# Queries and keys of an attention block projected two batches ahead, with two DMA queues for the first batch's strips

## The diff under test

The queries and keys of batch 1 are projected at the start, right behind those of batch 0, into PSUM banks of their own; those of batches 2 and 3 in units 5 and 6 of the batch two ahead of them (before: units 0 and 1 of the batch one ahead). The transposes of the layer norms of batches 2 and 3 go to units 0 and 2 of batch 0. The products that make the rows of the modulation (`rows_by_batch`) come behind the scores of unit 1, and their copies (`rows_out`) behind that unit's largest scores; before, both stood ahead of unit 0. For batch 0, ScalarE's queue issues the transfers of the keys and SyncE's those of the queries; for the other batches SyncE issues both. The semaphores of the spills are split into one set for queries and one for keys. On SyncE's queue the first load of shared weights and the zeroing of the slots move behind the strips of batch 1 and later ones.

```diff
--- before.py
+++ after.py
@@ -264,7 +264,7 @@
         s_proj = sem("s_proj")
         s_chi = sem("s_chi")
         s_clo = sem("s_clo")
-        s_spill = [sem(f"s_spill{j}") for j in range(HALVES)]
+        s_spill = [[sem(f"s_spill{n}{j}") for j in range(HALVES)] for n in "qk"]
         s_strip = [sem(f"s_strip{j}") for j in range(HALVES)]
         s_wrs = sem("s_wrs")
         s_lgt = sem("s_lgt")
@@ -369,32 +369,30 @@
         def blocks_of(tile, odd):
             return tile[:, 0:WIDE[odd] // P, :]
 
+        def spill(queue, qk, b, m):
+
+            queue.wait_ge(s_clo, 4 * b + 2 * qk + m + 1)
+            dram = (q_dram, k_dram)[qk][b, m]
+            for at, part in enumerate((c_hi[qk], c_lo[qk], c_hi[qk])[0:2 + qk]):
+                queue.dma_start(dram[:, at, :, :], part[:, m, :].bitcast(fp32)).then_inc(s_spill[qk][2 * b + m], 16)
+
+        def strips(queue, qk, b, m):
+
+            half = 2 * b + m
+            queue.wait_ge(s_spill[qk][half], 16 * (2 + qk))
+            if half >= HR:
+                queue.wait_ge(s_s, QP * (half - HR + 1))
+            rows_of = (q_dram, k_dram)[qk][b, m].rearrange("(a i) u d n -> i (u d) a n", i=2)
+            for i in range(2):
+                for part in range(2):
+                    at = slice(2 * STR * i + STR * part, 2 * STR * i + STR * part + STR)
+                    first = D * part * qk
+                    queue.dma_start(st[qk][at, half % HR, :, :], rows_of[i, first:first + STR]).then_inc(s_strip[half], 16)
+
         @block.sync
         def _(sp):
             def load_x(b):
                 sp.dma_start(x_sb[:, TB * b:TB * b + TB, :], x_tiles[:, TB * b:TB * b + TB, :]).then_inc(s_xload[b], 16)
-
-            def spill(qk, b, m):
-
-                sp.wait_ge(s_clo, 4 * b + 2 * qk + m + 1)
-                dram = (q_dram, k_dram)[qk][b, m]
-                for at, part in enumerate((c_hi[qk], c_lo[qk], c_hi[qk])[0:2 + qk]):
-                    sp.dma_start(dram[:, at, :, :], part[:, m, :].bitcast(fp32)).then_inc(s_spill[2 * b + m], 16)
-
-            def strips(b, m):
-
-                half = 2 * b + m
-                sp.wait_ge(s_spill[half], 16 * 5)
-                if half >= HR:
-                    sp.wait_ge(s_s, QP * (half - HR + 1))
-                for i in range(2):
-                    for part in range(2):
-                        at = slice(2 * STR * i + STR * part, 2 * STR * i + STR * part + STR)
-                        sp.dma_start(st[0][at, half % HR, :, :],
-                                     q_dram[b, m].rearrange("(a i) u d n -> i (u d) a n", i=2)[i]).then_inc(s_strip[half], 16)
-                        sp.dma_start(st[1][at, half % HR, :, :],
-                                     k_dram[b, m].rearrange("(a i) u d n -> i (u d) a n", i=2)[i, D * part:D * part + STR]
-                                     ).then_inc(s_strip[half], 16)
 
             load_x(0)
             load_x(1)
@@ -413,22 +411,30 @@
             slots_by_block = slots_x.rearrange("(r p) c -> p r c", p=P)
             slots_by_pair = slots_x[0:PAIRS * SW, :].rearrange("(r t p) c -> p r t c", p=P, t=TB)
             part = PAIRS // G
-            for b in range(B):
+            def zero_slots(b):
+                for t in range(TB):
+                    sp.dma_start(slots_by_pair[:, b * part:(b + 1) * part, t, :],
+                                 zeros[:, t:t + 1, :].to_broadcast([P, part, XW])).then_inc(s_zero, 16)
+
+            for m in range(2):
+                spill(sp, 0, 0, m)
+            for m in range(2):
+                strips(sp, 0, 0, m)
+            for b in range(1, B):
                 for qk in range(2):
                     for m in range(2):
-                        spill(qk, b, m)
+                        spill(sp, qk, b, m)
                 for m in range(2):
-                    strips(b, m)
-                if b == 0:
+                    for qk in range(2):
+                        strips(sp, qk, b, m)
+                if b == 1:
                     sp.wait_ge(s_zeros, 4)
-                if b == 1:
                     sp.wait_ge(s_wqks, 2)
                     sp.wait_ge(s_modp, 1)
                     sp.wait_ge(s_wos, 2)
                     load_shared(sp, 0)
-                for t in range(TB):
-                    sp.dma_start(slots_by_pair[:, b * part:(b + 1) * part, t, :],
-                                 zeros[:, t:t + 1, :].to_broadcast([P, part, XW])).then_inc(s_zero, 16)
+                zero_slots(b - 1)
+            zero_slots(B - 1)
             sp.dma_start(slots_by_block[:, PAIRS * TB:BLOCKS, :],
                          zeros[:, 0:1, :].to_broadcast([P, SINGLES, XW])).then_inc(s_zero, 16)
             sp.dma_start(acc[T:T + TB * P, :].rearrange("(t p) c -> p t c", p=P), zeros[:, :, 0:C]).then_inc(s_zero, 16)
@@ -738,7 +744,7 @@
 
 
 
-        FIRST_BANKS, TASK_BANK = (5, 4), 7
+        FIRST_BANKS, TASK_BANK = ((5, 4), (3, 6)), 7
 
         def weights_of(qk, k):
 
@@ -748,13 +754,13 @@
         def parts_of(tile, qk, k):
             return tile[:, qk, k, :].rearrange("p (g r d) -> p g r d", g=G, d=D)
 
-        QK_BANK = lambda qk, b: TASK_BANK if b else FIRST_BANKS[qk]
+        QK_BANK = lambda qk, b: TASK_BANK if b >= 2 else FIRST_BANKS[b][qk]
         V_BANK = lambda b: TASK_BANK if b else 2
 
         TASKS = {U: (kind, U // NP + step) for U in range(UNITS)
-                 for slot, kind, step, first, end in ((0, "q", 1, 0, B - 1), (1, "k", 1, 0, B - 1), (2, "ln", 2, 0, 1),
-                                                      (2, "oc", -1, 1, B), (3, "v", 1, 0, B - 1), (4, "ln", 3, 0, 1),
-                                                      (4, "po", -1, 1, B), (7, "ch", -1, 1, B))
+                 for slot, kind, step, first, end in ((0, "ln", 2, 0, 1), (2, "ln", 3, 0, 1), (2, "oc", -1, 1, B),
+                                                      (3, "v", 1, 0, B - 1), (4, "po", -1, 1, B), (5, "q", 2, 0, B - 2),
+                                                      (6, "k", 2, 0, B - 2), (7, "ch", -1, 1, B))
                  if U % NP == slot and first <= U // NP < end}
 
         @block.tensor
@@ -776,7 +782,6 @@
             def rows_by_batch():
 
                 pe.wait_ge(s_wmod[1], 16)
-                pe.wait_ge(s_hful, KC * 2)
                 for i, m in enumerate((GA, GB, SB, CB)):
                     cols = slice((m - GA) * C, (m - GA + 1) * C)
                     last = products(pe, ps[0:B, 6 + i // 2, (i % 2) * C:(i % 2 + 1) * C],
@@ -862,13 +867,14 @@
 
             def bank_free(kind, b):
 
-                before_task = {("q", 1): (s_gstep, 3), ("q", 2): (s_hful, 4 * KC), ("q", 3): (s_h2l, 1), ("ln", 2): (s_clo, 8),
-                               ("ln", 3): (s_v, 2), ("v", 1): (s_hful, 3 * KC)}.get((kind, b))
-                if before_task is None:
-                    before_task = {"k": (s_clo, 4 * b + 2), "oc": (s_clo, 4 * (b + 3)) if b < B - 2 else (s_h2l, b),
-                                   "v": (s_otl, b - 1), "po": (s_v, b + 3) if b < B - 2 else (s_otl, b + 1),
-                                   "ch": (s_yg, b + 1)}[kind]
-                pe.wait_ge(*before_task)
+                previous = {"q": (s_v, b), "k": (s_clo, 4 * b + 2), "v": (s_hful, KC * B) if b == 1 else (s_otl, b - 1),
+                            "oc": (s_h2l, b) if b else (s_clo, 4 * (B - 1)), "po": (s_v, min(b + 3, B)), "ch": (s_yg, b + 1),
+                            "ln": (s_gstep, 3) if b == 2 else (s_hful, KC * b)}[kind]
+                if kind == "q" and b == B - 1:
+                    previous = (s_yg, b - 2)
+                if kind == "ch" and b == 0:
+                    previous = (s_clo, 4 * B)
+                pe.wait_ge(*previous)
 
             def task(kind, b):
                 bank_free(kind, b)
@@ -891,12 +897,16 @@
             project(1, 0)
             pe.wait_ge(s_wvs, 2)
             value_products(0)
-            rows_by_batch()
+            project(0, 1)
+            project(1, 1)
             pe.wait_ge(s_maskr, 2)
             for U in range(3):
                 if U == 1:
+                    pe.wait_ge(s_clo, 4 * 2)
                     pe.wait_ge(s_v, 1)
                 scores(U)
+                if U == 1:
+                    rows_by_batch()
             transposes(0)
             for U in range(UNITS):
                 if U + 3 < UNITS:
@@ -1073,7 +1083,7 @@
                 act.wait_ge(s_proj, 2 * b + qk + 1)
                 if b:
                     for m in range(2):
-                        act.wait_ge(s_spill[2 * b - 2 + m], 16 * 5)
+                        act.wait_ge(s_spill[qk][2 * b - 2 + m], 16 * (2 + qk))
                 for m in range(2):
                     last = act.activation(c_hi[qk][:, m, :], ps[:, QK_BANK(qk, b), m * N:(m + 1) * N], ACT.Identity,
                                           bias=bqk_sb[:, qk, m:m + 1])
@@ -1122,6 +1132,12 @@
             act.wait_ge(s_bk, 4)
             for qk in range(2):
                 heads_high(qk, 0)
```

(11 more changed lines are left out.)

## The program it belongs to

```python
mod = (_silu(L0_c) @ L0_wmod).reshape(L0_c.shape[0], 6, 1, -1)
sa, ca, ga, sb, cb, gb = (mod[:, 0], mod[:, 1], mod[:, 2], mod[:, 3], mod[:, 4], mod[:, 5])
ga = (2 * (ga >= 0) - 1) * jnp.maximum(jnp.abs(ga), 0.25)
gb = (2 * (gb >= 0) - 1) * jnp.maximum(jnp.abs(gb), 0.25)
h = _layernorm(x, axis=-1) * (1 + ca) + sa
# attention of h
q = (h @ Wq.T + bq).reshape(B, N, H, D).transpose(0, 2, 1, 3)     # k, v likewise
scores = jnp.einsum('bhqd,bhkd->bhqk', q, k) * SCALE
attn = jax.nn.softmax(jnp.where(mask[None, None], NEG_INF, scores), axis=-1)
out = jnp.einsum('bhqk,bhkd->bhqd', attn, v).transpose(0, 2, 1, 3).reshape(B, N, C)
x = x + ga * (out @ Wo.T + bo)
h = _layernorm(x, axis=-1) * (1 + cb) + sb
x = x + gb * ffn(h)                                               # router, 8 experts, 2 shared
```

## Where the time went without the edit

| | |
|---|---|
| median of three runs | 438.92 us |
| the profiled execution | 441.51 us |
| its span | 439.8 us |
| TensorE busy (matmul) | 373.4 us, 85% |
| VectorE busy | 286.3 us, 65% |
| ScalarE busy | 227.4 us, 52% |
| GpSimd busy | 108.2 us, 25% |
| mean granted TensorE clock | 0.925 |

### Profiler output for the unedited kernel

How to read it: one execution, slowest core, us unless ns; L and a number is a source line. 1 busy time by engine, 2 the same in 40 slices (tenths; PEclk the granted TensorE clock), 3 DMA queues, 4 the chain that set the end, 5 groups by cost and what they waited for, 6 DMA issues and landing times.

```text
span 439.8 us, 8152 instructions
## 1 busy us (share of the span) xinstructions
PE 373.4 (85%) x2744; PEld 323.6 (74%) x2744; DVE 286.3 (65%) x643; ACT 227.4 (52%) x520; POOL 108.2 (25%) x124
## 2 busy tenths in 40 slices
PE   4625875997978979999989988999999999999950
PEld 4513753774755658888868878999999999999950
DVE  4813581664766894625696356788888888888830
ACT  1611562672763864237422345666666676676620
POOL 4120332000000010000007525033334343434332
PEclk9985795996997988999999989999999999999995
DMA  7367379467179006997607241732323232423262
GB/s 272 149 191 167 74 264 261 147 185 164 43 192 237 1 0 264 364 355 285 264 0 260 79 78 42 115 60 48 60 48 60 48 61 49 69 48 72 33 148 24
DMA packets 36353, 58.03 MB, mean 132 GB/s; under 512 B 6516, under 2 KB 32372, under 8 KB 34904
## 3 DMA queue, kind: packets, MB, share of 16 engines
q1 hardware_dynamic: 29080, 45.85, 33.4%
q0 software_dynamic: 6832, 11.33, 13.8%
q10 hardware_dynamic: 416, 0.53, 0.3%
HBM read 41.87 MB, written 16.87 MB: 134 GB/s over the span
## 4 chain that ended last, share of the span: by engine, by line
PE 53%; DVE 13%; DMA 12%; ACT 7%; issue 5%; POOL 4%; SPq 4%; POOLq 0%; ACTq 0%; DVEq 0%
PE ps L668 40%; DMA k_dram<-c_hik 4%; DMA st_k<-k_dram 4%; POOL slots_x L576 3%; PE ps L837 3%; PE ps L853 3%; PE ps L819 2%; PE ps L824 2%; DVE w_lo L1593 2%; DMA wqk_raw<-in_wqk 2%; ACT w_hi L1212 2%; DVE nmax L1300 2%; SPq L393 1%; DMA slots_x<-x_all,slot_i 1%; SPq L395 1%
## 5 line engine op out<-in xcount | busy, mean ns | idle before, releaser
L1593 DVE TENSOR_TENSOR w_lo<-w_raw,w_hi 128x768 fp32r<-128x768 f32 x72 | 68.9, 957 | 10.8 <-ACT w_hi L1212 7.8
L1212 ACT ACTIVATE w_hi<-w_raw 128x768 fp32r x72 | 60.3, 837 | 0.0
L594 POOL DMA_INDIRECT acc<-y_out,of_slot x23 | 36.7, 1595 | 93.3 <-DVE y_out L1606 90.9
L1300 DVE TENSOR_REDUCE nmax<-ps 128x2 f32<-128x256 f32 x64 | 32.5, 549 | 36.5 <-PE ps L824 36.4
L1087 ACT ACTIVATE p_sb<-ps,nmax 128x256 f32<-128x256 f32 (+1 forms) x128 | 43.4, 439 | 15.2 <-DVE nmax L1300 15.2
L1210 ACT ACTIVATE r_f<-ps 128x256 f32<-128x256 f32 (+1 forms) x75 | 25.0, 334 | 47.1 <-PE ps L668 44.8
L668 PE MATMUL ps<-xt_hi,w_hi 128*128 128x256 f32 x160 | 47.8, 299 | 0.7
L819 PE MATMUL ps<-mask_r,ident_r 128*128 128x384 f32 x64 | 22.2, 434 | 27.8 <-DMA st_k<-k_dram 24.7
L668 PE MATMUL ps<-xt_hi,w_lo 128*128 128x256 f32 x160 | 45.5, 285 | 0.0
L668 PE MATMUL ps<-xt_lo,w_hi 128*128 128x256 f32 x160 | 45.5, 284 | 0.0
L668 PE MATMUL ps<-xt_lo_odd,w_hi 128*128 128x128 f32 x140 | 38.6, 275 | 0.0
(11 more groups left out here) (248 smaller groups left out, 1048.0 us busy)
## 6 DMA issues: line engine op xcount, KB each, us to landing
w_raw<-in_experts SPq DMA_DIRECT2D x8, 1920.0 KB, 12.7
st_q<-q_dram SPq DMA_DIRECT2D x32, 128.0 KB, 3.7
st_k<-k_dram SPq DMA_DIRECT2D x32, 128.0 KB, 4.0
w_raw<-in_shared SPq DMA_DIRECT2D x2, 1920.0 KB, 8.8
slots_x<-zeros SPq DMA_DIRECT2D x8, 260.0 KB, 5.9
k_dram<-c_hik SPq DMA_DIRECT2D x16, 128.0 KB
xg<-slots_x SPq DMA_DIRECT2D x8, 256.0 KB, 2.9
x_all<-in_x SPq DMA_DIRECT2D x4, 256.0 KB, 4.2
```

Of the source, the lines that this page charges most:

```text
L594: pool.indirect_dma_start(acc[:, :], bass.IndirectOffsetOnAxis(ap=of_slot[:, block, AT_TOKEN - C:AT_TOKEN - C + 1].bitcast(i32), axis=0), ...
L1212: act.activation(w_hi[:, tile, :], next_weights(2, eid, tile), ACT.Copy).then_inc(s_wh, 1)
L1300: last = dve.tensor_reduce(nmax[:, U % MR, 2 * qt:2 * qt + 2], ps[:, 2 * (U % 2):2 * (U % 2) + 2, QK[qt]:QK[qt] + (qt + 1) * P], AX.X, ALU ...
L1593: dve.tensor_tensor(w_lo[:, tile, :], next_weights(2, eid, tile), w_hi[:, tile, :].bitcast(fp32), ALU.subtract).then_inc(s_wlo, 1)
```

## On the chip

The kernel now needs 4.7% less time.

The changed kernel takes 417.88 us (median of four runs, 417.12 to 418.38) against 438.52 us for the kernel before beside it (median of four runs, 435.75 to 441.0): a ratio of 0.9529 with a 95% interval of 0.947 to 0.9589. That is 20.6 us less; 24 were forecast. The profiled execution took 417.6 us, its span is 415.9 us. The profiled execution of before (441.51 us) was a long one of its kernel, so the two traces lie 23.9 us apart in span, 3 us more than the medians do.

The account below looks back on a forecast made before the run. TensorE was taken to bound attention except in waits for strips. Waits 14.1, clock 6.5, projections 3.5 and queues 3, less 3.5 back, gave 23.6, rounded to 24: 438.9 - 24 = 415 us, between 406 and 425.

Parts of the forecast that it names:

- What bounds the stage, and what the change removes: Attention: TensorE bounds it except waits for strips before batches 1, 2 and 3; projecting earlier removes all three, 14.1 us.
- The clock behind each wait: After each strip wait TensorE runs 4 to 5 us at the lower clock, about 2.2 us lost each, 6.5 in all.
- new small waits on VectorE and ScalarE: In the shorter batches, mostly batch 3, where these engines also split weights: another 2 us back.
- A pair of projections moved into the first wait: Batch 1's projections (2.09 and 1.63 us) move where TensorE idles; batch 2 loses its pair: 3.5 us off the path.
- Two queues start the scores 3 us sooner: At the start, for the first strips: two queues halve the issues that filled 3.25 us after the keys' spill; 3 us sooner.
- Row products in a gap, and ScalarE's late first exponentials, 1.5 us back: First scores: row products stand between them, mostly in a gap; ScalarE issues transfers and two casts before exponentials; 1.5 us lost.
- The sum: Whole kernel: 14.1 + 6.5 + 3.5 + 3 - 3.5 = 23.6 us gained, rounded to 24.
- what follows attention: The part behind the attention stage: unchanged, should slide forward whole.

## Looking back

### Why the prediction was right, and which of its terms were off

**What bounds the stage, and what the change removes: right.** The forecast was that TensorE bounds attention except where it waits for the strips of queries and keys ahead of batches 1, 2 and 3 (7.19, 3.01 and 3.89 us), and that projecting earlier removes the three waits. It did; in the changed kernel no wait for strips is left but the first. The main cause of the gain is the projecting ahead: with the old order of the projections and everything else of the change kept, the kernel took 443.5 us against 437.4 us for the kernel before on the same chip, 1.2% slower, and the waits were back at 7.32, 2.57 and 3.40 us; with the projections ahead the ratio is 0.953, and 0.949 when run again. So without this one part nothing of the gain of 20.6 us is left, and the rest of the change costs about 5 us (3 to 7). What the projecting ahead would bring by itself, on the kernel before, was not run.

**The clock behind each wait: right in kind, too small in size.** The forecast had TensorE at the lower clock for 4 to 5 us behind each of the three waits. It put 6.5 us on these three stretches, and then took 2 us off for new small waits on VectorE and ScalarE: 4.5 us net. Batches with equal work show 3.0 us behind the first wait (30.73 us less the 3.01 of wait, against 24.71), 2.8 behind the second (32.01 less 3.89, against 25.31) and 1.8 behind the third (32.05 against 30.23): 7.6 us, net of any new waits. The granted clock of these stretches rose from 0.89, 0.87 and 0.87 of full speed to 1.00, 1.00 and 0.97. That it is the idle engine which brings the lower of the two levels, 1.2 instead of 2.4 GHz, was shown by filling: with only the projections of batches 2 and 3 put back to one batch ahead, TensorE waited 2.86 and 3.43 us for strips and the clocks of the stretches behind were 0.94 and 0.90; with spare mask products run during these waits they were 1.00 and 0.99, and the two stretches fell from 30.38 and 31.46 us to 28.29 and 30.03. The Trainium skill's "TensorE: Matmul & The Clock Gate", Part 1, says that the gate's default is the throttled state and that activity releases it; these runs agree. The third slow stretch costs least, most likely because VectorE paces that batch: it is busy for 27.63 of 30.23 us there at the upper clock, and for 27.14 of 32.05 in the kernel before.

**A pair of projections moved into the first wait: right.** The forecast took 3.5 us for it, from 2.09 and 1.63 us on the chain. With the row products at their old place and the rest of the change kept, the stretch from the first scores to those of batch 1 is 24.18 us; before it was 34.98, less 7.19 of wait 27.79: 3.6 us. The forecast said that batch 2 loses its pair. By its units that is so; but cut at the scores, the stretch that gets shorter is the first, from which the pair of batch 1 goes, while the pairs of batches 2 and 3 lie in the second and third stretch before and after the change.

**Two queues start the scores 3 us sooner: wrong.** This is the step that failed. The distance from the first projection to the first scores was 20.15 us before and 20.25 after (20.35 in a second run). With all transfers of the first batch back on SyncE's queue it was 19.70 us, and the kernel took 0.950 of the kernel before, against 0.953 and 0.949 with two queues. The forecast counted the issues as time on the chain that would go, and took the transfers behind them as unchanged. The issues ahead of the two transfers on the chain did shrink, by 2.5 us in all (from 2.06 to 1.44 us ahead of the spill's, from 3.25 to 1.36 ahead of the strips'). But the transfers grew by 1.7 us, the spill's from 4.32 to 4.81 us and the strips' from 4.03 to 5.21, and ScalarE's issues of the spill took 5 us for six, 23.74 to 28.68, where 0.57 us is the usual time of one on SyncE's. The 0.8 us that were left did not show at the scores, because the first projections took 5.50 us instead of 4.58, longer at the lower clock; why the clock rose later there is open. Nor can the 0.8 us be put down to the second queue: from the first product of the values to the first scores it is 15.76 us in the kernel before, 14.96 and 15.06 in two traces of the changed kernel, and 14.71 with one queue for the first batch. The Trainium skill's "DMA: Bandwidth & Descriptors", section "Issuing engines are not separate DMA queues", has it that transfers from any issuing engine run on the same 16 DMA engines, and that several issuers save only the time of issue; the shorter issues and the longer transfers of these runs agree.

**Row products in a gap, and ScalarE's late first exponentials, 1.5 us back: nearly right in size, for a wrong reason.** The forecast moved the products that make the rows of the modulation in between the first scores, and had them mostly fit a gap there. The 16 row products took 4.94 us, part of them at the lower clock, not 3.62 as before at the upper one, and started behind the second scores, where the gap is 0.85 us. The third scores began 8.16 us after the first instead of 4.21. With the row products put back ahead of the first scores they began 4.21 us after the first, so ScalarE's transfers and casts had no part in it. Of these 3.95 us 1.9 came back, because the row products kept TensorE at work and the upper clock came with the third scores, 8.2 us behind the first, instead of 12.9 us behind them; from the third scores to those of batch 1 the granted clock was 0.91 instead of 0.78. Net 2.1 us.

**The sum.** From the first projection to the end of attention the traces differ by 149.92 - 126.76 = 23.2 us: 14.1 of waits, 7.6 of clock, 3.6 of projections, less 0.1 at the start and 2.1 for the row products; the forecast was 23.6 for the same stretch, 3.1 us too much at the start and 3.1 too little on the clock, so part of its closeness is two errors that cancel. The measured gain of 20.6 us is smaller, with an interval of 18.0 to 23.2 us; run again, beside seven runs of the kernel before, the change gained 21.8 us. The profiled executions differ by 23.9 us, since that of before (441.51 us) is above its median of 438.5. Two pieces of this difference are not of the stage. Ahead of the first projection the changed kernel stands 1.1 us behind, in loads that the change does not touch. And what follows attention, which the forecast had as unchanged, took 272.3 us instead of 274.2. That these belong to what separates 20.6 from 23.2 us is likely, and was not shown.

### What to carry to other kernels

A wait of a few microseconds that recurs at each stage costs its own length and 2 to 3 us more where TensorE is the pace behind it, because the clock falls: here 14.1 us of waits were worth 21.7. So a producer whose result goes through DRAM should be put a whole round trip earlier than its consumer, in a place where the engine idles anyway; and a filler moved into a gap must be priced at the clock of that gap (4.94 us, not 3.62). A second issuing queue shortens a chain only if the transfers behind the last issue do not grow by what the issues save: here 2.5 us of issues went and 1.7 us of transfer came.

### What the runs showed that was not expected

Short waits were enough to bring the lower clock, and not always at once. In the kernel with the projections of batches 2 and 3 put back to one batch ahead, TensorE waited 2.86 and 3.43 us; the first mask products behind these waits still took 0.62 us at 90.28 and 120.66, and behind the first of them the transposes and value products took 1.54 and 1.51 us where 0.87 and 0.86 are the times at the upper clock. With all projections put back, a wait of 2.57 us came behind work at the upper clock (mask products of 0.52 us at 99.25), and the mask products right behind it took 1.01 us at 105.22. The changed kernel lost the upper clock once more too, in batch 0: behind a wait of 1.82 us for exponentials its transposes took 1.54 us at 49.88, where 0.88 us had been enough at 46.20.

The first load of modulation weights, issued in the same way in all kernels, took 4.5 us to land before the change, 6.4 after it, 4.7 with one queue for batch 0 and 7.2 in the kernel with filled waits; the first projection began between 15.11 and 17.66 us with it. Two profiled executions of the changed kernel had 16.82 and 17.18 us, closer together than that. But times of one kernel also spread, from 435.75 to 441.0 us for the kernel before and from 422.95 to 428.37 for the one with filled waits. Whether such an offset of 1 to 2 us belongs to a program or to an execution, and where it comes from, was not found. Comparing stretches between fixed events, and not end times, was what told the small terms apart.
